# Third layer's self-attention: queries, keys and values from one product instead of folded keys

### What does this kernel compute?

```python
def casual_attention(q, k, v):
    score = jnp.einsum('bcn,bcm->bnm', q, k)
    score = jax.nn.softmax(score, axis=-1)
    return jnp.einsum('bnm,bcm->bnc', score, v)
th = conv1x1(feature_map, w_theta).reshape(B, L, HW)   # conv1x1 scales w by C ** -0.5
ph = conv1x1(feature_map, w_phi).reshape(B, L, HW)
g = conv1x1(feature_map, w_g).reshape(B, L, HW)
lat = casual_attention(th, ph, g).reshape(B, L, H, W)
sa_out = gamma_sa * conv1x1(lat, w_o) + feature_map
enc = conv1x1(sa_out, w_theta).reshape(B, L, HW)
phi_c = jnp.broadcast_to(concepts.T[None], (B, L, concepts.shape[0]))
lat2 = casual_attention(enc, phi_c, phi_c).reshape(B, L, H, W)
return gamma_moca * conv1x1(lat2, w_o) + sa_out
```

### Which lines change?

The keys are no longer folded. One product with a packed matrix `w_tpg` of 128 columns gives, in 32-row groups, the queries twice (with the values' 16 rows behind each copy) and the keys twice. ScalarE copies the query and value rows with a scale, VectorE copies the key rows. Each half of the scores is then a product over 16 rows, in a row group of its own, and two transposes turn the values into columns. The product and the scaling that made `w_keys`, and POOL's copy of the values' weights, are gone. The step lists of TensorE, ScalarE and VectorE for the last two layers are new.

```diff
-            mm(bank[7][:, 0:NCON], p1("w_th", L), p1("con_t", L), start=True, stop=True)
-            mm(bank[7][:, NCON:NCON + C], p1("w_ph", L), p1("w_th", L), start=True, stop=True).then_inc(ev["con_mm"], 1)
+            mm(bank[7][:, 0:NCON], p1("w_th", L), p1("con_t", L), start=True, stop=True).then_inc(ev["con_mm"], 1)
...
             def project(b):
                 pe.wait_ge(ev["x2_done"], b + 1)
-                mm(bank[2 * b][:, 0:HW], w_keys[:, :], x2[:, b, :], start=True,
+                mm(bank[2 * b][:, 0:HW], p1("w_tpg"), x2[:, b, :], start=True,
                    stop=True).then_inc(ev["n_proj"], 1)
 
             def scores(b):
+                pe.wait_ge(ev["a_queries"], b + 1)
                 pe.wait_ge(ev["a_keys"], b + 1)
-                pe.wait_ge(ev["w_g_keys"], 1)
                 for i in range(NCH):
-                    m = mm(bank[2 * b + i][:, 0:L + HW], pixels(x2, b, i), keys[:, b, :], start=True, stop=True)
+                    r = slice(GAP * i, GAP * i + L)
+                    mm(bank[2 * b + i][:, 0:HW], q3[r, b, i:HW:NCH], k3[r, b, :], start=True, stop=True)
+                for i in range(NCH):
+                    r = slice(GAP * i, GAP * (i + 1))
+                    m = nc.tensor.transpose(bank[2 * b + i][:, HW:HW + GAP], q3[r, b, i:HW:NCH], ident[r, r])
                 m.then_inc(ev["n_score"], 1)
...
             def turn_self(b):
+                pe.wait_ge(ev["a_g_sb"], b + 1)
...
-            def copy_keys(b):
+            def copy_queries(b):
                 act.wait_ge(ev["n_proj"], b + 1)
-                nc.scalar.copy(keys[:, b, L:L + HW], bank[2 * b][:, 0:HW]).then_inc(ev["a_keys"], 1)
+                nc.scalar.mul(q3[:, b, :], bank[2 * b][0:QK, 0:HW], 1.0 / C).then_inc(ev["a_queries"], 1)
...
-                nc.scalar.copy(gt[:, b, :, 0:L], psum[:, 2 * b:2 * b + 2, 0:L]).then_inc(ev["a_g_sb"], 1)
+                nc.scalar.mul(gt[:, b, :, 0:L], psum[:, 2 * b:2 * b + 2, HW + L:HW + 2 * L], float(C)).then_inc(ev["a_g_sb"], 1)
...
+            def copy_keys(b):
+                dve.wait_ge(ev["n_proj"], b + 1)
+                nc.vector.tensor_copy(k3[:, b, :], bank[2 * b][QK:2 * QK, 0:HW]).then_inc(ev["a_keys"], 1)
...
             def keys_by_dve(b):
+                dve.wait_ge(ev["f_k"], b)
...
 VectorE's list, first steps
-            for step, b in ((gate_rows, 0), (gate_columns, 0), (t3_first, 0), (gate_rows, 1), (gate_columns, 1),
-                            (gate_rows, 2), (gate_columns, 2), (gate_rows, 3), (gate_columns, 3), (max_self, 0),
+            for step, b in ((gate_rows, 0), (gate_rows, 1), (gate_columns, 0), (gate_columns, 1), (t3_first, 0),
+                            (gate_rows, 2), (gate_columns, 2), (gate_rows, 3), (copy_keys, 0), (copy_keys, 1),
+                            (gate_columns, 3), (max_self, 0), (copy_keys, 2), (max_self, 1), (max_self, 2),
+                            (copy_keys, 3), (spread_self, 0), (max_self, 3), (add_self, 0), (spread_self, 1),
...
 ScalarE's list, first steps
-            for step, b in ((relu_x2, 0), (copy_keys, 0), (relu_x2, 1), (relu_x2, 2), (copy_keys, 1),
-                            (copy_values, 0), (exp_self, 0), (copy_keys, 2), (relu_x2, 3), (turned_self, 0),
+            for step, b in ((relu_x2, 0), (relu_x2, 1), (copy_queries, 0), (copy_queries, 1), (relu_x2, 2),
+                            (copy_queries, 2), (copy_values, 0), (exp_self, 0), (copy_values, 1), (relu_x2, 3),
+                            (turned_self, 0), (copy_values, 2), (copy_queries, 3), (exp_self, 1), (exp_self, 2),
...
 TensorE's list, first steps
-            for step, b in ((project, 0), (scores, 0), (project, 1), (project, 2), (scores, 1), (turn_self, 0),
-                            (scores, 2), (apply_self, 0), (project, 3), (turn_self, 1), (out_self, 0),
+            for step, b in ((project, 0), (project, 1), (scores, 0), (project, 2), (scores, 1), (scores, 2),
+                            (turn_self, 0), (project, 3), (apply_self, 0), (scores, 3), (turn_self, 1),
...
+    w_tpg = np.zeros((C, 2 * NCH, GAP), f32)
+    w_tpg[:, 0:NCH, 0:L] = g2("w_theta").T[:, None, :]
+    w_tpg[:, NCH:2 * NCH, 0:L] = g2("w_phi").T[:, None, :]
+    w_tpg[:, 0:NCH, L:2 * L] = g2("w_g").T[:, None, :]
```

More of the change, by code:

```diff
@@ L49 @@
         ("w2_blocks", NT * P), ("cm2_blocks", P), ("cm3_rep", C), ("w3_rep", C), ("b3_row", C),
-        ("ca_w1", MIP), ("ca_wh", C), ("ca_ww", C), ("con_t", NCON), ("con", NCH * L1), ("w_th", C), ("w_ph", C), ("w_g", L),
+        ("ca_w1", MIP), ("ca_wh", C), ("ca_ww", C), ("con_t", NCON), ("con", NCH * L1), ("w_th", C), ("w_tpg", P),
         ("w_o_rep", C), ("w_qk3", P), ("w_v3", C),
@@ L192, in build @@
         con_key = sb("con_key", [P, NCON])
-        w_keys = sb("w_keys", [P, C])
-        keys = sb("keys", [P, B, L + HW])
         wide = prob
@@ L228, in build @@
             "x2_done "
-            "n_proj a_keys n_score n_max n_exp n_rinv n_tp n_pt_sb n_av "
-            "a_g_sb ones a_wide a_out a_done con_mm w_keys w_g_keys "
+            "n_proj a_queries a_keys n_score n_max n_exp n_rinv n_tp n_pt_sb n_av "
+            "a_g_sb ones a_wide a_out a_done con_mm con_key "
             "e_score e_max e_exp e_rinv e_tp e_pt_sb e_av e_wide e_out e_done "
@@ L348, in _ @@
             pool.wait_ge(d_late, 16)
-            nc.gpsimd.tensor_copy(keys[:, :, 0:L], p1("w_g").unsqueeze(1).broadcast_to([P, B, L])).then_inc(ev["w_g_keys"], 1)
             for b in range(1, B):
@@ L510, in exp_self @@
                 for i in range(NCH):
-                    nc.scalar.activation(prob[:, b, i, :], bank[2 * b + i][:, L:L + HW], ACT.Exp,
+                    nc.scalar.activation(prob[:, b, i, :], bank[2 * b + i][:, 0:HW], ACT.Exp,
                                          bias=nmax[:, b, i:i + 1]).then_inc(ev["n_exp"], 1)
@@ L565, in turned_chunk @@
                                last_turned(b, i).rearrange("p (j s) -> p j s", j=NCH)).then_inc(ev["f_pt_sb"], 1)
-            for step, b in ((relu_x2, 0), (copy_keys, 0), (relu_x2, 1), (relu_x2, 2), (copy_keys, 1),
-                            (copy_values, 0), (exp_self, 0), (copy_keys, 2), (relu_x2, 3), (turned_self, 0),
-                            (copy_values, 1), (exp_self, 1), (copy_values, 2), (exp_self, 2), (copy_keys, 3),
-                            (turned_self, 1), (turned_self, 2), (copy_values, 3), (exp_self, 3), (exp_concepts, 0),
+            for step, b in ((relu_x2, 0), (relu_x2, 1), (copy_queries, 0), (copy_queries, 1), (relu_x2, 2),
+                            (copy_queries, 2), (copy_values, 0), (exp_self, 0), (copy_values, 1), (relu_x2, 3),
+                            (turned_self, 0), (copy_values, 2), (copy_queries, 3), (exp_self, 1), (exp_self, 2),
+                            (turned_self, 1), (copy_values, 3), (turned_self, 2), (exp_self, 3), (exp_concepts, 0),
                             (turned_self, 3), (turned_concepts, 0), (exp_concepts, 1), (turned_concepts, 1),
[L572 to L577, removed]
+                            (exp_concepts, 2), (queries, 0), (keys_last, 0), (turned_concepts, 2), (exp_concepts, 3),
+                            (values3, 0), (turned_concepts, 3), (keys_last, 1), (queries, 1), (exp_last, 0),
+                            (values3, 1), (values3, 2), (queries, 2), (keys_last, 2), (turned_last, 0), (queries, 3),
+                            (exp_last, 1), (exp_chunk, 4), (exp_chunk, 5), (values3, 3), (turned_last, 1),
+                            (exp_chunk, 6), (turned_chunk, 4), (exp_chunk, 7), (turned_chunk, 5), (turned_chunk, 6),
+                            (turned_chunk, 7)):
                 step(b)
@@ L785, in _ @@
             nc.vector.tensor_scalar(con_key[:, :], bank[7][:, 0:NCON], float(C) ** -0.5, None,
-                                    ALU.mult).then_inc(ev["w_keys"], 1)
-            nc.vector.tensor_scalar(w_keys[:, :], bank[7][:, NCON:NCON + C], 1.0 / C, None,
-                                    ALU.mult).then_inc(ev["w_keys"], 1)
+                                    ALU.mult).then_inc(ev["con_key"], 1)
             a = LATE_AT["cm1_b"][0]
@@ L904, in t3_first @@
                                         ALU.add).then_inc(ev["t3_first"], 1)
+            def copy_keys(b):
+                dve.wait_ge(ev["n_proj"], b + 1)
+                nc.vector.tensor_copy(k3[:, b, :], bank[2 * b][QK:2 * QK, 0:HW]).then_inc(ev["a_keys"], 1)
             def max_self(b):
                 dve.wait_ge(ev["n_score"], b + 1)
-                nc.vector.tensor_reduce(nmax[:, b, :], psum[:, 2 * b:2 * b + 2, L:L + HW], AX.X, ALU.max,
+                nc.vector.tensor_reduce(nmax[:, b, :], psum[:, 2 * b:2 * b + 2, 0:HW], AX.X, ALU.max,
                                         negate=True).then_inc(ev["n_max"], 1)
@@ new lines, in _ @@
+            for step, b in ((gate_rows, 0), (gate_rows, 1), (gate_columns, 0), (gate_columns, 1), (t3_first, 0),
```

(35 more changed lines are left out.)

### What does the profiler show before the change?

The page is one execution under the profiler, slowest core; times in us unless marked ns, Lnnn a source line. Parts: engine busy times, 40 slices in busy tenths (PEclk is TensorE's granted clock), DMA queues, the critical chain, the costliest instruction groups (busy, mean ns, idle before and its releaser), DMA issues.

```text
span 112.4 us, 2140 instructions
## 1 busy us (share of the span) xinstructions
PE 105.0 (93%) x762; PEld 88.7 (79%) x762; DVE 80.5 (72%) x248; ACT 51.9 (46%) x150; POOL 17.1 (15%) x28
## 2 busy tenths in 40 slices
PE   5999998989999999989999799996999999999991
PEld 5988878858868988989997485794789998677571
DVE  1599558479899886965995545668564796688871
ACT  5151595997241243140104412234785627768760
POOL 5009994000000000000000000004400003333000
DMA  3999910000000000000000000000000000000112
GB/s 75 295 371 417 425 77 6 0 0 0 3 0 0 0 0 9 0 0 0 0 6 0 0 0 6 3 0 0 0 6 0 0 0 0 0 6 0 47 54 86
DMA packets 3321, 5.31 MB, mean 47 GB/s; under 512 B 496, under 2 KB 2928, under 8 KB 3184
## 3 DMA queue, kind: packets, MB, share of 16 engines
q1 hardware_dynamic: 3168, 5.18, 13.0%
q10 hardware_dynamic: 144, 0.01, 0.1%
HBM read 4.66 MB, written 0.52 MB: 46 GB/s over the span
## 4 chain that ended last, share of the span: by engine, by line
PE 54%; issue 18%; DVE 16%; ACT 8%; POOL 2%; POOLq 0%; DVEq 0%; ACTq 0%
PE psum L1025 14%; PE psum L1374 4%; PE psum L1109 3%; PE psum L1366 3%; PE psum L1150 3%; PE psum L1348 2%; PE psum L1419 2%; PE psum L1432 2%; PE psum L1452 2%; PE psum L1187 2%; PE psum L1356 2%; PE psum L1384 2%; PE psum L1128 2%; PE psum L1402 2%; ACT xc L385 2%
## 5 line engine op out<-in xcount | busy, mean ns | idle before, releaser
L353 POOL TENSOR_TENSOR att_s<-xc,x 128x256 f32<-128x256 f32 x3 | 2.4, 803 | 59.6 <-DVE xc L897 59.6
L1109 PE MATMUL psum<-spin 128*128 128x256 f32 x49 | 8.9, 337 | 1.2 <-DVE spin L586 1.2
L1109 PEld LDWEIGHTS psum<-spin 128*128 128x128 f32 x49 | 7.7, 234 | 1.7 <-DVE spin L586 1.2
L359 POOL TENSOR_SCALAR att_c<-x,gbv 128x256 f32<-128x256 f32 x4 | 3.8, 962 | 19.2 <-DVE x L946 19.2
L1025 PE MATMUL psum<-mixed_x,w_mix_cam 128*128 128x256 f32 x24 | 6.4, 384 | 0.0
L1025 PE MATMUL psum<-mixed_x,w_raw_cam 128*128 128x256 f32 x24 | 6.2, 379 | 0.0
L1043 PE MATMUL psum<-mixed_s,w_mix_out_s 128*128 128x128 f32 x48 | 6.2, 275 | 0.0
L596 DVE TENSOR_TENSOR mixed_x<-wide_x 128x256 f32<-128x256 f32 x8 | 4.5, 622 | 2.3 <-DMA wide_x<-in_x 2.3
L1025 PE MATMUL psum<-mixed_x,w_raw_sam 128*128 128x256 f32 x24 | 6.1, 399 | 0.0
L1043 PEld LDWEIGHTS psum<-mixed_s,w_mix_out_s 128*128 128x128 f32 x48 | 5.9, 192 | 0.1
L1043 PE MATMUL psum<-mixed_c,w_mix_out_c 128*128 128x128 f32 x48 | 5.7, 275 | 0.0
(11 more groups left out here) (247 smaller groups left out, 267.8 us busy)
## 6 DMA issues: line engine op xcount, KB each, us to landing
par<-in_late SPq DMA_DIRECT2D x1, 1493.5 KB, 8.0
wide_x<-in_x SPq DMA_DIRECT2D x2, 288.0 KB, 3.6
w_raw_sam<-in_w_sam SPq DMA_DIRECT2D x3, 192.0 KB, 3.9
w_raw_cam<-in_w_cam SPq DMA_DIRECT2D x3, 192.0 KB, 4.3
w_raw_out_s<-in_w_out SPq DMA_DIRECT2D x3, 192.0 KB, 4.4
w_raw_out_c<-in_w_out SPq DMA_DIRECT2D x3, 192.0 KB, 4.5
out<-y SPq DMA_DIRECT2D x2, 128.0 KB, 1.7
out<-y SPq DMA_DIRECT2D x4, 64.0 KB, 1.5
```

Of the source, the lines that this page charges most:

```text
L353: nc.gpsimd.tensor_tensor(t3[:, b, :], t2[:, b, :, :].rearrange("p h w -> p (h w)"), x1[:, b, :], ALU.add).then_inc(ev["t3_done"], 1)
L359: nc.gpsimd.tensor_scalar(x3b[:, b, :], x3[:, b, :], gbv[:, 0:1], None, ALU.add).then_inc(ev["f_xb"], 1)
L1109: mm(bank[k][:, 0:HW], spin[:, 0:P], spin[:, :], start=True, stop=True, skip_group_check=True)
```

### What were the times without the change?

| | before |
|---|---|
| median of 2 runs | 116.07 us (113.85 and 118.28) |
| profiled execution: time, span | 114.21 us, 112.4 us |
| TensorE matmul busy | 105.0 us, 93% of the span |
| VectorE busy | 80.5 us, 72% |
| ScalarE busy | 51.9 us, 46% |
| POOL busy | 17.1 us, 15% |
| chain that ended last | TensorE 54%, issue 18%, VectorE 16%, ScalarE 8% |

### What was predicted before the run?

TensorE was taken to set the pace. Savings of 0.4 (scores), 0.2 (folding), 0.5 (waits) and 0.2 us (later lists) sum to 1.3 us off 114.2 us: 112.9 us predicted, range 111.0 to 115.6.

### Did it help?

Change in run time: +6.8%.

| | before | after |
|---|---|---|
| median | 116.27 us (10 executions, 113.66 to 118.28) | 123.09 us (11 executions, 120.86 to 126.24) |
| ratio | | 1.0684, 95% interval 1.0604 to 1.0764 |
| profiled execution: time, span | 114.21 us, 112.4 us | 120.86 us, 119.1 us |
| granted TensorE clock, mean of that span | 1.000 | 0.928 |
| TensorE matmul busy | 105.0 us | 112.8 us |

The change was forecast to gain 1.3 us; between the profiled executions it costs 6.65 us. TensorE is busy longer by 7.8 us, with 768 matmul records instead of 762; the other engines stay within 0.5 us.

The account below looks back on a forecast made before the run.

Parts of the forecast that it names:

- TensorE sets the pace, so count its time.: From 74 us to the end TensorE waits only 1.1 us on other engines, so its time and few waits were counted.
- Scores at 0.63 us and two transposes at 0.2 us, for 0.93 us.: Third layer's scores, per image: 0.30 us saved, 0.2 us given back to value transposes; net 0.1 us, 0.4 us in all.
- The folding product is worth some 0.2 us.: Dropping the product that folds the keys, 128 columns priced from 0.46 us for 272, saves some 0.2 us.
- 0.5 us of waits gone at the start, 0.2 us from the later lists.: Two projections ahead of the third layer's first scores remove half of 1.1 us of waits; later lists give 0.2 us.
- The first sum: VectorE's first sum comes after four gating steps instead of two, beginning near 76.1 instead of 75.72 us.
- The way to slower: VectorE's key copies starve TensorE.: Copies queue behind gating and maxima; TensorE starves 0.6 us for each of four images: 116.6 us; slower by over 2%, chance 0.11.

### Why was the prediction wrong?

**The main cause.** TensorE's granted clock falls to half inside the third layer, and it does so with the new score products, which use 16 of the array's 128 rows where the old ones used all. With nothing but the operands of these products put over 128 rows, the changed kernel ran at clock 1.0 in 116.3 us, and at 0.957 in 119.9 us, about the clock (0.956) of a traced execution that fell ahead of the layer alone. With 64 rows and the same product times, one of four executions held 1.0 (116.7 us) and the others took 121.5 to 124.7 us. With 16 rows, one product after the other, none of four was above 0.943, and they took 122.1 to 129.8 us; the changed kernel itself was never above 0.928 in 13 executions. Waits do not explain it: with 128, 64 and 16 rows TensorE waited the same 0.8 and 0.6 us at the layer's start. Nor do the lists: the kernel before with the new lists held its clock in the layer. That fewer rows do it in this stretch is shown; why is not. The same 16-row products in the last layer ran at clock 1.0 in the traces before and after, 0.63 us a pair.

**What the clock costs.** Two pairs of executions, each pair of one kernel, price it. With scores over 128 rows, the fall ahead of the layer costs 119.9 - 116.4 = 3.5 us. With 64 rows, 16.9 us at half clock from within the layer on (2 x (1 - 0.931) x 122.8) cost 124.6 - 116.7 = 7.9 us, 0.47 us each. The profiled execution of the change has both falls: 3.5 us, and 6.7 us at half clock in the layer for 3.1 us, together 6.6 us of the 6.65 us between 114.21 and 120.86 us. This sum is an estimate. It leaves the change itself about even at full clock, where it was never seen. A second estimate agrees: with scores over 128 rows, at clock 1.0, the scores and transposes of the four images took 4.9 us on the chain, the new form takes 0.67 to 0.74 us an image, and 116.3 us less the difference of 2.0 to 2.3 us is 114.0 to 114.3 us, the time before.

**The part that is not new.** The fall ahead of the layer does not need the new score form: the old form with the new lists showed it in its trace (clock 0.956, 118.6 us), and the kernel before has executions at the same clock and 118.1 us, though none of these was traced. Whether every execution of the changed kernel has it stays open, as only one was traced; why the chip grants it in some executions and not in others wasn't tried. The change adds more than this fall: by their mean clocks the kernel before spent up to about 10.7 us of an execution at half clock (2 x (1 - 0.954) x 116.4) and the changed one about 17 to 34 us, both estimates. And without it the change still loses: with the new form and the old lists the clock fell in the layer alone, for some 17 us, and the time was 121.6 us.

The steps of the prediction:

- *TensorE sets the pace, so count its time.* The pace-setter was right: TensorE carries 80% of the chain after. The step that failed is the one that priced its pieces: all prices came from rows at clock 1.0, and a loss of clock had no term in the sum and no place among the ways to slower. The falls cost an estimated 6.6 us, 3.1 of them in the layer. At 0.5 the score pair takes 1.15 us instead of 0.64, and the other products of the stretch pay too (the 17-column products 1.60 instead of 0.81 us).
- *Scores at 0.63 us and two transposes at 0.2 us, for 0.93 us.* The products were about right, 0.64 and 0.70 us for the two pairs that ran wholly at full clock and counted on the chain; the two transposes were priced too high and add 0.03 to 0.04 us there. At full clock the form gains about 0.19 to 0.26 us an image, more than the 0.1 us forecast.
- *The folding product is worth some 0.2 us.* Taking out it and its scaling alone gained about 0.45 us (113.66 and 113.83 against 114.03 and 114.37 us), a rough size.
- *0.5 us of waits gone at the start, 0.2 us from the later lists.* Wrong even at full clock. The first sum comes 0.36 us later against the first gating step, as forecast, but TensorE's waits grew: with the new lists and scores over 128 rows, at clock 1.0, it waited 0.8 us for the relu, 0.6 us for the queries and 0.2 us for a copy, 1.6 us against 1.1 us before. The new lists in the kernel before cost about 0.9 us at clock 1.0 (115.12 against 114.03 and 114.37 us, one execution).
- *The way to slower: VectorE's key copies starve TensorE.* That the change is slower by over 2% had 0.11, and where it came true it was for another reason. A wait for a key copy was seen once, 0.6 us for the first image with the new form and the old lists, and not for four images. In the changed kernel's trace TensorE waits for no other engine from 74 us on, and with scores over 128 rows it waits for ScalarE's queries and not for the keys.

The waits of the changed kernel with scores over 128 rows, at clock 1.0 (TensorE line, what it waited for, us, times, longest):

```profile
PE psum L1340 <- ACT xc L492: 0.8, 1, 0.8
PE psum L1349 <- ACT q L498: 0.6, 1, 0.6
PE psum L1371 <- ACT pt_sb L513: 0.2, 1, 0.2
```

The page "TensorE: Matmul & The Clock Gate" of the Trainium skill, section "Part 1: The HAM clock gate", says that the array's clock passes a gate set by how busy the array has been, at 1.2 or 2.4 GHz. The two levels agree with the trace (0.50 and 1.00). Its table pairs the half rate with an idle engine; here the measurement decides: with 64 rows the clock fell within 2 us after a stretch in which TensorE was busy 3.76 of 4 us, and with 128 rows the same 3.76 us kept it.

### What carries over to other kernels?

A product over fewer rows can save little TensorE time and cost the clock of the products around it: the new form saved some 0.19 to 0.26 us an image at full clock and brought an estimated 0.47 us of loss for each us at half clock. Before pricing such a change from rows at full clock, see how the kernel already stands: executions of one kernel in two groups (here 114 and 118 us, at 1.0 and 0.956) show that its clock can fall. Then a change to fewer rows needs a forecast for either level; that the two groups warn of it is a reading of this one case.

### What did the runs show of the hardware that was not expected?

- Busy time does not tell whether the clock holds. Score products of equal time (1.11 us a pair) and equal waits kept the clock at 1.0 in the layer with 128 rows; with 16 none of four executions, and with 64 one of four, ran at 1.0.
- Two 16-row products in different row groups ran side by side in 0.64 us for the pair; in one row group the pair took about 1.0 us (1.11 us with its last, modelled end), and up to 2.07 us at half clock.
- The clock fell without an idle engine: in the stretch before the first fall of the profiled execution TensorE was busy 3.89 of 4 us. Some of its products there, from 70.3 us on, go over 1 and 32 rows, as the second layer has them; that these bring that fall was not tested.
